# State-space scan with each head's output by feature instead of by token

### What is the reference?

```python
def selective_scan(x, A, Bm, Cm, dt, chunk):
    ...
    x_dt = xp * dt[None, None, :, None, None]
    Lm = jnp.where(diff >= 0, decay[:, None, None] ** jnp.maximum(diff, 0), 0.0)
    CB = jnp.einsum('bchqn,bchkn->bchqk', Cp, Bp)
    y_diag = jnp.einsum('bchqk,bchkp->bchqp', CB * Lm[None, None], x_dt)
    decay_rev = decay[:, None] ** (chunk - 1 - idx)[None, :]
    states = jnp.einsum('bchtn,bchtp->bchnp', Bp * decay_rev[None, None, :, :, None], x_dt)
    ...
    y_off = jnp.einsum('bchtn,bchnp->bchtp', Cp, h_carry) * decay_out[None, None, :, :, None]
    y = (y_diag + y_off).transpose(0, 1, 3, 2, 4).reshape(Bb, L, H, P)
    return y
```

### What does the change do?

The output of a head is computed as features x tokens: the padded values are the weights, the scores the moving side, and a pair of heads fills one of four groups of 32 output columns of the array (32 partitions of PSUM). The carried term has the same form. The transposes at the end are gone. Scores of even and odd heads are issued in turn. ScalarE copies C as well as B. VectorE adds the skip term while it reads PSUM; GpSimd adds the carried term and multiplies with the gate, and clears the padded values once for each group. The output decay is now an array of 128 x 256, computed once by two activations (not shown, like the wider constants).

```diff
-                    "xv": [M[:, 6144:6400], M[:, 6400:6656]], "xr": M[:, 6656:6912],
-                    "ys": [M[:, 6912:7168], M[:, 7168:7424]],
+                    "xv": [M[:, 6144:6656], M[:, 6656:7168]], "XV": M[:, 6144:7168], "xr": M[:, 7168:7424],
                     "HS": M[:, 7424:7552].rearrange("p (j c) -> p j c", j=4),
-                    "yt": [M[:, 7552:7808], M[:, 7808:8064]], "tmp": M[:, 6848:7360],
+                    "yt": [M[:, 7552:7808], M[:, 7808:8064]], "off": M[:, 8064:8192], "tmp": M[:, 6848:7360],
...
-                for nme, by in (("bp", c.A), ("cp", c.D)):
+                for nme in ("bp", "cp"):
                     for n in range(2):
-                        ps = c.bank(pe, n, by, (kh, nme, n))
+                        ps = c.bank(pe, n, c.A, (kh, nme, n))
                         for i in range(2):
                             p = 4 * hh + 2 * n + i
                             ins = pe.e.matmul(ps[:, i * 256:(i + 1) * 256], wv(nme)[:, p * 128:(p + 1) * 128],
                                               XT[:, b * 256:(b + 1) * 256], start=True, stop=True)
                         ins.then_inc(*c.P.inc((kh, nme, n, "pe")))
                     yield
-                pe.wait_ge(c.A, (kh, "bp", 1))
-                pe.wait_ge(c.D, (kh, "cp", 1))
+                pe.wait_ge(c.A, (kh, "cp", 1))
                 for j in range(2):
                     sl = slice(j * 128, j * 128 + 128)
-                    for odd in range(2):
-                        r = slice(64 * odd, 64 * odd + 64)
-                        ps = c.bank(pe, odd, c.D, (kh, j, odd, "cb"))
-                        for i in range(4):
-                            ins = pe.e.matmul(ps[:, i * 128:(i + 1) * 128], BT[r, i, sl], CT[r, i, sl], start=True,
+                    ps = [c.bank(pe, odd, c.D, (kh, j, odd, "cb")) for odd in range(2)]
+                    for i in range(4):
+                        for odd in range(2):
+                            r = slice(64 * odd, 64 * odd + 64)
+                            ins = pe.e.matmul(ps[odd][:, i * 128:(i + 1) * 128], BT[r, i, sl], CT[r, i, sl], start=True,
                                               stop=True)
-                        ins.then_inc(*c.P.inc((kh, j, odd, "cb_pe")))
+                    ins.then_inc(*c.P.inc((kh, j, "cb_pe")))
                     yield
                     ps = c.bank(pe, 0, c.D, (kh, j, "y"))
                     pe.wait_ge(c.D, (k, j, "xv"))
                     for odd in range(2):
                         pe.wait_ge(c.D, (kh, j, odd, "cb"))
                         for i in range(4):
-                            h = 2 * i + odd
-                            ins = pe.e.matmul(ps[:, h * 16:(h + 1) * 16], v["cb"][odd][:, i * 128:(i + 1) * 128],
-                                              xv[j][:, (8 * hh + h) * 16:(8 * hh + h + 1) * 16], start=True, stop=True)
-                    ins.then_inc(*c.P.inc((kh, j, "y_pe")))
+                            h = 8 * hh + 2 * i + odd
+                            ins = pe.e.matmul(ps[32 * i:32 * i + 32, 0:128], xv[j][:, 32 * h:32 * h + 32],
+                                              v["cb"][odd][:, i * 128:(i + 1) * 128], start=odd == 0, stop=odd == 1)
                     if j == 0:
+                        ins.then_inc(*c.P.inc((kh, j, "y_pe")))
                         p2 = c.bank(pe, 1, c.A, (kh, "bT"))
                         for i in range(4):
                             ins = pe.e.transpose(p2[:, i * 128:(i + 1) * 128], BT[:, i, sl], ident)
                         ins.then_inc(*c.P.inc((kh, "bT_pe")))
                         yield
-                        ps = c.bank(pe, 0, c.D, (kh, "hs"))
+                        ps = c.bank(pe, 1, c.D, (kh, "hs"))
                         pe.wait_ge(c.A, (kh, "bT"))
                         pe.wait_ge(c.D, (k, "xr"))
                         for i in range(4):
...
                         p2 = c.bank(pe, 1, c.D, (kh, "off"))
                         pe.wait_ge(c.D, (kh, "hs"))
                         for i in range(4):
-                            ins = pe.e.matmul(p2[:, i * 32:(i + 1) * 32], CT[:, i, sl], v["HS"][:, i, :], start=True,
+                            ins = pe.e.matmul(p2[32 * i:32 * i + 32, 0:128], v["HS"][:, i, :], CT[:, i, sl], start=True,
                                               stop=True)
                         ins.then_inc(*c.P.inc((kh, "off_pe")))
                         yield
+            ps = c.bank(pe, 0, c.D, (k, "out"))
+            for hh in range(2):
+                pe.wait_ge(c.G, (k, hh, "gated"))
             for j in range(2):
-                ps = c.bank(pe, j, c.D, (k, j, "yt"))
-                pe.wait_ge(c.D, ((k, 1), j, "y"))
-                for n in range(2):
-                    ins = pe.e.transpose(ps[:, n * 128:(n + 1) * 128], v["ys"][j][:, n * 128:(n + 1) * 128], ident)
-                ins.then_inc(*c.P.inc((k, j, "ys_tr")))
-            yield
-            ps = c.bank(pe, 0, c.D, (k, "out"))
-            for j in range(2):
-                pe.wait_ge(c.D, (k, j, "ytg"))
-                for n in range(2):
-                    ins = pe.e.matmul(ps[:, j * 128:(j + 1) * 128], v["yt"][j][:, n * 128:(n + 1) * 128],
-                                      wv("outp")[:, n * 128:(n + 1) * 128], start=n == 0, stop=n == 1)
+                for hh in range(2):
+                    ins = pe.e.matmul(ps[:, j * 128:(j + 1) * 128], v["yt"][hh][:, j * 128:(j + 1) * 128],
+                                      wv("outp")[:, hh * 128:(hh + 1) * 128], start=hh == 0, stop=hh == 1)
             ins.then_inc(*c.P.inc((k, "out_pe")))
...
+        def padded(x):
+            return bass.AP(tensor=x.tensor, offset=x.offset, ap=[x.ap[0], [64, 8], [48, 2], [1, 16]])
+
         def dve_scan(dve, c, k, b, v, kn):
-            VT, GT, Z = v["VT"], v["GT"], v["Z"]
+            VT, Z = v["VT"], v["Z"]
             dve.wait_ge(DD[LANES], "drev")
+            dve.wait_ge(c.G, (k[0], "scan", "zeros"))
             for j in range(2):
                 dve.wait_ge(c.P, (k, j, "vt"))
-                vt3 = c.ps[j][:, 0:256].rearrange("p (h d) -> p h d", d=16)
+                vt = c.ps[j][:, 0:256]
                 if j == 0:
-                    dve.e.tensor_tensor(v["xr"].rearrange("p (h d) -> p h d", d=16), vt3, bc16(DREV, 16),
-                                        ALU.mult).then_inc(*c.D.inc((k, "xr")))
-                dve.e.tensor_tensor(v["xv"][j].rearrange("p (h d) -> p h d", d=16), vt3, bc16(DTv, 16),
-                                    ALU.mult).then_inc(*c.D.inc((k, j, "xv")))
...
-                for n in range(2):
-                    dve.wait_ge(c.P, (kh, "cp", n, "pe"))
-                    dve.e.tensor_copy(v["CT"][:, 2 * n:2 * n + 2, :],
-                                      c.ps[n][:, :].rearrange("p (h n) -> p h n", h=2)).then_inc(*c.D.inc((kh, "cp", n)))
+                yt = v["yt"][hh]
+                yield
                 yield
                 for j in range(2):
                     for odd in range(2):
                         n0 = 8 * odd + 4 * hh
                         dve.wait_ge(DD[LANES], ("lm", n0 + 3))
-                        dve.wait_ge(c.P, (kh, j, odd, "cb_pe"))
+                        dve.wait_ge(c.P, (kh, j, "cb_pe"))
                         dve.e.tensor_tensor(v["cb"][odd], c.ps[odd][:, :],
                                             LM[:, n0:n0 + 4, :].rearrange("p h q -> p (h q)"), ALU.mult).then_inc(
                             *c.D.inc((kh, j, odd, "cb")))
                     yield
-                    ys = v["ys"][j][:, ysl]
                     if j == 0:
                         dve.wait_ge(c.P, (kh, j, "y_pe"))
-                        dve.e.tensor_copy(ys, c.ps[0][:, 0:128]).then_inc(*c.D.inc((kh, j, "y")))
-                        yield
+                    else:
+                        dve.wait_ge(AD[LANES], "dout")
+                        dve.wait_ge(c.P, (kh, "off_pe"))
+                        if hh:
+                            dve.wait_ge(c.G, (k, 0, "sum"))
+                        dve.e.tensor_tensor(v["off"], c.ps[1][:, 0:128], DOUT[:, hh, :], ALU.mult).then_inc(
+                            *c.D.inc((kh, "off")))
+                    gl = slice((2 * b + j) * 128, (2 * b + j + 1) * 128)
+                    dve.e.scalar_tensor_tensor(yt[:, j * 128:(j + 1) * 128], VT[:, hh, gl], wv("dpar")[:, hh:hh + 1],
+                                               c.ps[0][:, 0:128], ALU.mult, ALU.add).then_inc(*c.D.inc((kh, j, "y")))
+                    yield
+                    if j == 0:
                         dve.wait_ge(c.P, (kh, "hs_pe"))
-                        dve.e.tensor_tensor(v["HS"], c.ps[0][:, 0:128].rearrange("p (j c) -> p j c", j=4),
+                        dve.e.tensor_tensor(v["HS"], c.ps[1][:, 0:128].rearrange("p (j c) -> p j c", j=4),
                                             wv("bm64").unsqueeze(1).to_broadcast([128, 4, 32]), ALU.mult).then_inc(
```

(109 more changed lines are left out.)

### What does the profiler show before the change?

One profiled execution on the slowest core, in us unless ns is written; L12 is line 12 of the kernel. 1 busy time (PEld: TensorE's weight loads), 2 busy tenths in 40 slices (PEclk: granted clock), 3 DMA queues, 4 the chain that ended last, 5 costly groups with the idle time before them and its releaser, 6 DMA issues.

```text
span 4673.6 us, 76423 instructions
## 1 busy us (share of the span) xinstructions
PE 3463.1 (74%) x32014; PEld 2852.2 (61%) x32014; DVE 2821.5 (60%) x7418; ACT 1451.6 (31%) x3294; POOL 406.7 (9%) x309
## 2 busy tenths in 40 slices
PE   6768778687777456555665678995878799676888
PEld 4556655465556355555555566984756699565577
DVE  7555457654555777778777665447576743666335
ACT  2323233232232344444433342012434210242221
POOL 1000001200000111111111110001010100101000
PEclk8788778787798677777777897776989876688885
DMA  1000000000000100000000000000000000000000
GB/s 70 1 1 1 1 1 1 1 1 1 1 1 1 41 5 5 3 5 5 5 1 1 11 2 1 1 1 1 3 1 3 1 1 1 0 2 37 1 3 16
DMA packets 13543, 27.95 MB, mean 6 GB/s; under 512 B 784, under 2 KB 9232, under 8 KB 12688
## 3 DMA queue, kind: packets, MB, share of 16 engines
q1 hardware_dynamic: 13200, 23.06, 1.4%
HBM read 20.96 MB, written 2.10 MB: 5 GB/s over the span
## 4 chain that ended last, share of the span: by engine, by line
PE 56%; DVE 36%; issue 3%; POOL 2%; ACT 2%; DMA 0%; SPq 0%; POOLq 0%; DVEq 0%; ACTq 0%
PE ps L305 6%; PE ps L362 3%; DVE LN L251 3%; PE ps L1193 3%; PE ps L1651 3%; PE ps L449 3%; PE ps L1183 3%; PE ps L1171 3%; DVE RS L230 3%; DVE M L465 2%; PE ps L296 2%; DVE M L1747 2%; DVE M L1762 2%; PE ps L270 2%; PE ps L1958 2%
## 5 line engine op out<-in xcount | busy, mean ns | idle before, releaser
L278 ACT COPY LN<-ps 128x512 f32<-128x512 f32 (+6 forms) x432 | 227.2, 529 | 989.1 <-PE ps L270 263.5
L270 PE MATMUL ps<-cons,LN 128*128 128x128 f32 x672 | 142.3, 353 | 490.8 <-DVE LN L251 288.2
L465 DVE TENSOR_REDUCE M<-ps 128x6 f32<-128x768 f32 x384 | 363.9, 955 | 226.9 <-PE ps L449 94.9
L258 POOL TENSOR_TENSOR RS<-RS,MISC 128x4 f32<-128x4 f32 x216 | 220.1, 1019 | 3085.9 <-DVE RS L242 1900.3
L270 PEld LDWEIGHTS ps<-cons,LN 128*128 128x128 f32 x672 | 94.8, 176 | 592.6 <-DVE LN L251 302.8
L1688 PE MATMUL ps<-LN,wAB 128*128 128x128 f32 x1024 | 181.8, 348 | 288.5 <-ACT wAB L278 266.1
L1688 PEld LDWEIGHTS ps<-LN,wAB 128*128 128x128 f32 x1024 | 169.5, 257 | 298.4 <-issue 146.2
L362 PE MATMUL ps<-LN 32*128 32x256 f32 x1536 | 285.2, 446 | 61.9 <-DVE LN L501 38.3
L365 PE MATMUL ps<-LN 32*128 32x256 f32 x1536 | 323.8, 503 | 1.3 <-DVE M L465 1.3
L282 DVE COPY LN<-ps 128x512 f32<-128x512 f32 x144 | 97.8, 688 | 326.5 <-PE ps L1651 126.5
L1651 PE MATMUL ps<-LN 128*128 128x128 f32 x1024 | 148.0, 317 | 118.3 <-POOL LN L1809 118.3
(11 more groups left out here) (318 smaller groups left out, 8340.4 us busy)
## 6 DMA issues: line engine op xcount, KB each, us to landing
wAB<-wb SPq DMA_DIRECT2D x16, 256.0 KB, 2.8
LN<-wd SPq DMA_DIRECT2D x8, 512.0 KB, 6.7
wAB<-wa SPq DMA_DIRECT2D x1, 3840.0 KB, 16.8
wCs<-wc SPq DMA_DIRECT2D x1, 2336.0 KB, 10.5
XA<-xin SPq DMA_DIRECT2D x8, 256.0 KB, 8.0
y<-XA SPq DMA_DIRECT2D x8, 256.0 KB, 2.3
wAB<-wb SPq DMA_DIRECT2D x1, 1024.0 KB, 4.8
wAB<-wm SPq DMA_DIRECT2D x1, 1024.0 KB, 5.6
```

The source lines that it names most:

```text
L258: pool.e.tensor_tensor(c.r[:, 40:44], c.r[:, 36:40], mhalf, ALU.pow).then_inc(*c.G.inc((k, "rstd")))
L270: ins = pe.e.transpose(ps[:, n * 128:(n + 1) * 128], src[:, n, :], ident)
L278: act.e.copy(dst, ps).then_inc(*c.A.inc(named(k, done)))
L465: return dve.e.tensor_reduce(cols[:, 2 - 2 * h:4 - 2 * h, :, q.at], src, X_AX, ALU.max, negate=True)
```

### How fast was the old version?

| what | value |
|---|---|
| time, median of 3 (lowest to highest) | 4687.09 us (4677.83 to 4696.51) |
| the profiled execution: time, span | 4675.39 us, 4673.6 us |
| granted TensorE clock, mean of the span | 0.796 |
| busy over the span: PE, DVE, ACT, POOL | 3463.1, 2821.5, 1451.6, 406.7 us |
| line 1193 (values), first and last start | 2859.7 and 3986.5 us, in two stretches |
| line 1263 (scores times decay, DVE, 128x512), mean | 688 ns |
| line 1255 (copy of C, DVE, 128x512), mean | 689 ns |
| line 1313 (copy of B, ACT, 128x512), mean | 585 ns |
| line 1222 (transposes of the outputs, PE) | 0.85 us for each x4 piece of the chain of waits |
| line 258 (POOL tensor_tensor, 128x4), mean | 1019 ns |
| line 1809 (POOL tensor_tensor, 128x2048), mean | 4518 ns |

### Faster or slower?

Faster: a run takes 6.2% less time than it did.

The kernel after takes 4396.68 us (median of four runs, 4395.50 to 4400.12), against 4687.98 us before: a ratio of 0.938, with a 95% interval of 0.936 to 0.940, or 291 us less. The prediction was 4515 us with a range of 4455 to 4590 us, so the direction was right and the gain was forecast far too small.

The account below looks back on a forecast made before the run. TensorE was taken to bound the scan: 4.9 us saved per unit, times 32, gives 157 us at full clock, some 210 us at about 0.74; less 40 us for waits, about 170 us net, so 4515 us, range 4455 to 4590.

Parts of the forecast that it names:

- at the scan's mean of about 0.74: In the scan, the step from saved work to time: 157 us at full clock becomes some 210 us.
- The clock: In the scan, TensorE's granted clock, 0.77 in the stretch read, was taken at a mean of about 0.74 for the saving.
- The work taken off TensorE: In the scan, values, carried term, scores and dropped transposes save 4.9 us per half-head unit, 157 us at full clock.
- Two row halves halve the scores: In the scan, eight score matmuls on two row halves of TensorE fall from 1.64 to about 0.82 us.
- The 40 us charged for waits: Deducted because TensorE no longer covers VectorE, ScalarE and GpSimd everywhere; the other three lanes hide most of it.
- The two GpSimd operations: Before the output projection, two dependent operations it now waits for, estimated at 1.2 and 1.45 us.
- Groups that do not overlap: Full-height fp32 weights: only transposes saved, about 10 us; 16 projections wait about 3 us each; near 4725 us; slower 0.03.
- The rows of the attention stage: Guide for array groups: 48 instructions with 32-column weights in 1.52 us, so values fall from 1.69 to about 0.51 us.

### Why was the prediction wrong?

The main cause of the miss, and of about half of the gain, is that TensorE works at full clock in the scan after the change, where it had about 0.71 of it before. That was not foreseen. It is worth some 146 us of the 284 us between the kernel before, at 4680.9 us (median of seven runs), and the kernel after, at 4396.7 us; the other 138 us are work taken off TensorE, which was forecast about right. The step that failed is the one that turns the saved work into time, "at the scan's mean of about 0.74", which carried the clock of the kernel before over to the kernel after.

- **The clock (missed).** The prediction divided the saved work by a granted clock of 0.74 and let the remaining work run at that clock too. The kernel before had 0.72 and 0.70 in the 270 us of each of its two scan stretches in which TensorE was busy, the kernel after 1.00 in every stretch read with TensorE busy for 60 of 60 us. The price of it was measured: with the value matmuls of the kernel before streaming 128 columns instead of 16, the clock rose to 0.97 to 1.00 and the time fell from 4680.9 to 4534.5 us, although eight such matmuls then took 1.87 us at full clock where they had taken 1.77. (That run also took the heads in another order, which was not tried by itself.) The old value matmuls loaded 128 columns of weights to stream 16; the change makes the values the weights and streams the 128 columns of the scores. The Trainium skill, in "TensorE: Matmul & The Clock Gate", section "HAM oscillation — how this bites in real kernels", has as its rule that TensorE should have no long idle gaps. The records before show no gap and a clock at half speed all the same, and here the measurement decides: full-size weight loads with few streamed columns did not keep the clock up. The values are not all of it: the kernel before with only the scores of even and odd heads in turn took 4590.9 us, at a clock of about 0.77.

- **The work taken off TensorE (about right).** The work comes in 32 units, each one sequence with half of the heads. For one the prediction had 4.9 us at full clock, 157 us in all. The pieces measured are 2 x 1.12 for the values (1.69 to 0.57), 0.69 for the carried term (0.91 to 0.22), 2 x 0.55 for the scores (1.64 to 1.09) and about 0.22 for the transposes, together 4.25 us, or 136 us. With the clock up in both kernels, from the one with the widened values to the one after, the time fell by 138 us (4534.5 to 4396.7), of which at most 4 us undo the widening.

- **Two row halves halve the scores (mis-sized).** They were to go from 1.64 to 0.82 us and went to 1.09. With the old order put back in the new kernel it took 4431.0 instead of 4396.7 us, so the pairs are worth 34 us there and not the 52 us (2 x 0.82 x 32) of the prediction. A load of 64 rows by 128 columns still takes 187 ns on record, against 191 ns for 128 rows, which is a likely reason, but not one that a run shows.

- **The 40 us charged for waits (did not appear).** TensorE was idle for 1210.5 us of the profiled execution before and for 1216.2 us after, 6 us more, and no wait of it is on record between 2860 and 3000 us. The two GpSimd operations that were to add to the wait were quicker than interpolated between 1.02 us for 128x4 and 4.52 us for 128x2048: the 128x128 sum takes 455 ns and the 128x256 product 728 ns, against estimates of 1.2 and 1.45 us. The 1.02 us belong to a power and not to a sum or a product, so that row was a poor start.

- **Groups that do not overlap (the way to a slower kernel).** They overlap: four column groups with full-height fp32 weights are 3.0 times as fast as the old form (1.69 to 0.57 us). The rows of the attention stage, 48 instructions with 32-column weights in 1.52 us, were a fair guide: they had led to 0.51 us.

Had the clock stayed at 0.74, the measured work would have given 136 / 0.74 = 184 us, or about 4500 us, within the range. Not tried by themselves: the other moves of the change, the copies of C on ScalarE and the sums on GpSimd. That TensorE's idle time hardly changed speaks against a large effect of either.

### What carries over to other kernels?

When TensorE is busy without a break but its granted clock is well below 1, look at the shapes before taking that clock as given: a matmul with 128 columns of weights and 16 moving ones costs its loads and, here, the clock of everything around it: at 0.50 the eight scores beside it took 3.02 us instead of 1.64. Swap the operands so that the narrow side is the weights, and forecast such a change once at the old clock and once at full clock. A cheap test is to stream the same narrow columns several times over: if more work makes the kernel faster, as the 146 us did here, it was the clock.

### What did the runs show of the hardware that was not expected?

- The clock fell to half with TensorE busy for 7.00 of 7.00 us, and eight times the streamed columns in one kind of matmul kept it at 0.97 to 1.00: 146 us less time for more work.
- Streaming 128 columns instead of 16 behind the same weight load costs little: 1.78 against 1.69 us, or 1.87 against 1.77 us, for eight fp32 matmuls at full clock.
- Two row halves of 64 rows gave a factor of 1.5 (1.64 to 1.09 us), four column groups a factor of 3.0 (1.69 to 0.57 us), both in fp32.
- Scores in turn on the two row halves raised the clock as well, from about 0.71 to 0.77, so that the kernel gained 90 us from 35 us of shorter matmuls.
